# Attention with a routed expert layer on one core: softmax division moved behind the values product, expert tiles and weight conversion in another order

**Profiler page.** One profiled execution on the slowest core, in us unless ns is written; L12 is line 12 of the kernel. 1 busy time (PEld: TensorE's weight loads), 2 busy tenths in 40 slices (PEclk: granted clock), 3 DMA queues, 4 the chain that ended last, 5 costly groups with the idle time before them and its releaser, 6 DMA issues.

```text
span 10393.7 us, 163648 instructions
## 1 busy us (share of the span) xinstructions
PE 9359.3 (90%) x44592; PEld 7746.9 (75%) x44593; DVE 6757.1 (65%) x11583; ACT 4642.3 (45%) x7714; POOL 5192.8 (50%) x5081
## 2 busy tenths in 40 slices
PE   7788888888888599999999999999999999999998
PEld 5666666666666487888887888888888778878787
DVE  7777777777777465566655556656656555655555
ACT  6666666666666233333333333333333333333333
POOL 2333333333333465566655555656656555655554
PEclk9999999998999799999999999999999999999999
DMA  1111111010110355454554455545554454544454
GB/s 72 34 36 34 34 34 36 34 34 30 34 36 31 72 114 120 101 113 109 115 114 109 102 116 117 112 99 112 125 111 107 99 108 99 124 110 103 101 116 93
DMA packets 582616, 884.13 MB, mean 85 GB/s; under 512 B 321809, under 2 KB 395537, under 8 KB 582034
## 3 DMA queue, kind: packets, MB, share of 16 engines
q0 software_dynamic: 209920, 604.72, 26.3%
q1 hardware_dynamic: 372242, 274.31, 10.2%
HBM read 1031.23 MB, written 375.92 MB: 135 GB/s over the span
## 4 chain that ended last, share of the span: by engine, by line
PE 47%; issue 6%; DVE 4%; another core or an unknown queue 3%; DMA 3%; POOL 2%; SPq 1%; ACT 1%; DVEq 0%; POOLq 0%; ACTq 0%
PE bank L1473 33%; PE bank L1494 15%; DVE xT_lo L1384 2%; DMA gu_raw<-in_L_ffn_up_proj 1%; POOL xg L1266 1%; DMA out_rows<-rows_out,entry_now 1%; DVE gu_lo L1390 1%; DVE xT L1379 1%; DVE h L1402 0%; DMA xg<-xn_rows,gather_row 0%; ACT gu_hi L1312 0%; DVE h_hi L1405 0%; POOL out_rows L1278 0%; DVE h_lo L1407 0%
## 5 line engine op out<-in xcount | busy, mean ns | idle before, releaser
L1266 POOL DMA_INDIRECT xg<-xn_rows,gather_row x2304 | 2922.2, 1268 | 2774.4 <-DVE xT L1379 2110.6
L1473 PE MATMUL bank<-xT_hi,gu_hi 128*128 128x512 f32 (+2 forms) x6912 | 2595.2, 375 | 256.9 <-DVE xT_lo L1384 216.0
L1473 PE MATMUL bank<-xT_hi,gu_lo 128*128 128x512 f32 (+2 forms) x6912 | 2567.6, 371 | 3.6 <-issue 3.5
L1473 PE MATMUL bank<-xT_lo,gu_hi 128*128 128x512 f32 (+2 forms) x6912 | 2568.8, 372 | 1.5 <-issue 1.5
L1473 PEld LDWEIGHTS bank<-xT_hi,gu_hi 128*128 128x128 f32 x6912 | 1313.7, 190 | 485.2 <-DVE xT_lo L1384 177.9
L1323 ACT ACTIVATE gated<-bank 128x512 f32<-128x512 f32 x432 | 258.4, 598 | 2948.6 <-PE bank L1473 2887.4
L1473 PEld LDWEIGHTS bank<-xT_hi,gu_lo 128*128 128x128 f32 x6912 | 1314.9, 190 | 169.7 <-issue 5.0
L1473 PEld LDWEIGHTS bank<-xT_lo,gu_hi 128*128 128x128 f32 x6912 | 1316.5, 190 | 160.9 <-issue 1.2
L1494 PE MATMUL bank<-d_hi,h_hi 128*128 128x512 f32 x3162 | 1252.1, 396 | 97.6 <-DVE h_lo L1407 95.8
L1494 PE MATMUL bank<-d_lo,h_hi 128*128 128x512 f32 x3162 | 1240.6, 392 | 0.0
L1494 PE MATMUL bank<-d_hi,h_lo 128*128 128x512 f32 x3162 | 1239.2, 392 | 0.0
(11 more groups left out here) (161 smaller groups left out, 15624.1 us busy)
## 6 DMA issues: line engine op xcount, KB each, us to landing
gu_raw<-in_L_ffn_gate_proj SPq DMA_DIRECT2D x576, 384.0 KB
gu_raw<-in_L_ffn_up_proj SPq DMA_DIRECT2D x576, 384.0 KB
d_raw<-in_L_ffn_down_proj SPq DMA_DIRECT2D x144, 1536.0 KB
xg<-xn_rows,gather_row POOLq DMA_INDIRECT x2304
x_t<-in_x SPq DMA_DIRECT2D x64, 512.0 KB
out_rows<-x SPq DMA_DIRECT2D x64, 512.0 KB, 2.6
xn_rows<-xn SPq DMA_DIRECT2D x64, 512.0 KB
entry_in<-slot_table SPq DMA_DIRECT2D x580, 4.0 KB
```

What stands on the lines that cost most here:

```text
L1266: pool.indirect_dma_start(out=xg[:, m, :], out_offset=None, in_=quarter_rows, in_offset=bass.IndirectOffsetOnAxis(ap=gather_row[:, m:m + 1 ...
L1473: last = nc.tensor.matmul(bank[:, 0:cols], w[:, c, n, j * P:(j + 1) * P], v[:, c, 0:cols], start=(c == 0 and w is gu_hi and v is xT_hi), s ...
```

**Timings so far.**

| | before |
|---|---|
| median of 3 runs | 10366.1 us (10354.91 to 10422.54) |
| profiled execution, its own time | 10395.42 us |
| span of the profile | 10393.7 us |
| TensorE busy over the span | 9359.3 us (90%) |
| VectorE, ScalarE, GpSimd busy | 6757.1, 4642.3, 5192.8 us |
| mean granted TensorE clock | 0.962 |

**Reference program.**

```python
x = x + cross_attention(layernorm(x), ctx)      # x: 16 x 512 x 1024 fp32, ctx: 16 x 512 x 256
x = x + experts(layernorm(x))                   # both layernorms without weights, eps 1e-5

# cross_attention: 16 heads of 64, 4 groups of 4 heads that share keys = values = a slice of ctx
scores = einsum('bghsd,bgtd->bghst', q, k) / sqrt(64)
probs  = softmax(scores, axis=-1)
out    = einsum('bghst,bgtd->bghsd', probs, v)  # then @ Wc.T + bc

# experts: 32 experts, the 8 largest of a softmax over router logits, their weights made to sum to 1
w0 = ragged_dot(sorted_rows, gate_proj, group_sizes)   # 1024 -> 384
w1 = ragged_dot(sorted_rows, up_proj, group_sizes)     # 1024 -> 384
expert_out = ragged_dot(silu(w0) * w1, down_proj, group_sizes)   # 384 -> 1024, weighted and summed per token
```

**Change tried.** In attention the exponentials are transposed undivided. VectorE takes the reciprocals of four heads at once and turns them with a transpose of 32x32 squares; SyncE stores them in DRAM and reads them back spread over 64 partitions; GpSimd multiplies the sum of the values product (128x256 for a group of four heads) with them, and the hi and lo parts are made of that. GpSimd's work is dealt out over the heads, a step of its square-root iteration takes two instructions and not three, the rows of x are loaded two tiles ahead, and the transposes of the next tile's queries stand one head later.

In the expert stage the tiles with fewer columns are an expert's first ones. The table rows that scale the output are loaded between the gate and the up weights, and a wait for the down weights at the end of SyncE's loop is gone. The conversions of the first third of gate and up stay ahead of a tile's first product; those of the other two thirds follow in the next turn of the loop. The activated half of the output rows is interleaved anew with the splitting of the next rows.

```diff
-            ACT_HEADS = (1, 4, 9, 13)
+            INVERT = {4 * g + 2: g for g in range(G)}
             OUT_SUM = {0: (1, 2), 4: (1, 3), 8: (0, 0), 12: (0, 1)}
             OUT_SPLIT = {h + 1: back_group for h, back_group in OUT_SUM.items()}
...
-            NEXT_STATS, NEXT_NORM, NEXT_SPLIT, NEXT_QUERIES = (1, 2), 5, 6, (8, 9, 10, 11)
+            NEXT_STATS, NEXT_NORM, NEXT_SPLIT, NEXT_QUERIES = (1, 2), 5, 6, (9, 10, 11, 12)
...
+            SCATTERS = {8: (0,), 11: (1,), 12: (2,), 13: (3, 4), 14: (5, 6), 15: (7,)}
...
+                def widen_inverse(i, g):
+
+                    n = G * i + g
+                    hold(inverse_turned, n + 1)
+                    wait(sp, inverse_wide, 32 * n)
+                    for k in range(P // BLOCK):
+                        heads = slice(BLOCK * k + GROUP_HEADS * g, BLOCK * k + GROUP_HEADS * (g + 1))
+                        sp.dma_start(inv_dram[g % 2, :, BLOCK * k:BLOCK * (k + 1)], inv_turned[g % 2][heads, :]
+                                     ).then_inc(inverse_stored, 16)
+                    hold(inverse_stored, 64 * n + 64)
+                    wait(sp, onorm_ready, n - 1)
+                    for r in range(2):
+                        sp.dma_start(inv_wide[g % 2][HEAD_DIM * r:HEAD_DIM * (r + 1), :, :],
+                                     inv_dram[g % 2].rearrange("(a two) q -> two a q", two=2)[r:r + 1, :, :].to_broadcast([HEAD_DIM, 2, P])
+                                     ).then_inc(inverse_wide, 16)
...
+                    if not (isinstance(t.i, int) and t.i >= TILES - 2):
+                        load_x(t.i + 2, (t.s + 2) % SC)
...
+                    for g in range(G):
+                        widen_inverse(t.i, g)
+
+                for n in range(2):
+                    load_x(n, n)
...
+                    at, to, grown = ROOT, ROOT2, 1.0
                     for n in range(NEWTON_STEPS):
-                        last = n == NEWTON_STEPS - 1
-                        step(pool.tensor_scalar(column(ERR), column(ROOT), column(ROOT), column(VAR), ALU.mult, ALU.mult))
-                        step(pool.tensor_scalar(column(FIX), column(ERR), -0.5, 1.5, ALU.mult, ALU.add))
-                        step(pool.tensor_scalar(column(SCALE if last else ROOT), column(FIX), column(ROOT),
-                                                scale if last else None, ALU.mult, *((ALU.mult,) if last else ())))
-                    pool.tensor_scalar(column(SHIFT), mv[:, 0:1], column(SCALE), -1.0, ALU.mult, ALU.mult).then_inc(signal, 1)
+                        step(pool.tensor_scalar(column(ERR), column(at), column(at), column(VAR), ALU.mult, ALU.mult))
+                        step(pool.tensor_scalar(column(to), column(ERR), -3.0 * grown * grown, column(at), ALU.add, ALU.mult))
+                        at, to, grown = to, at, -2.0 * grown ** 3
+                    pool.tensor_scalar(column(SCALE), column(at), scale / grown, None, ALU.mult).then_inc(signal, 1)
+                    pool.tensor_scalar(column(SHIFT), mv[:, 0:1], column(at), -scale / grown, ALU.mult, ALU.mult).then_inc(signal, 1)
...
+                def normalise_out(i, g):
+
+                    n = G * i + g
+                    hold(osum_ready, 2 * n + 2)
+                    hold(inverse_wide, 32 * n + 32)
+                    hold(otlo_ready, n)
+                    pool.tensor_tensor(o_norm[:, :, :], o_sum[:, :, :], inv_wide[g % 2][:, :, :], ALU.mult
+                                       ).then_inc(onorm_ready, 1)
...
+                def scatter(j, ks):
...
+                    for h in range(H):
+                        if h in OUT_SUM and (t.back1 or not OUT_SUM[h][0]):
+                            normalise_out(t.i - OUT_SUM[h][0], OUT_SUM[h][1])
+                        if h == 2 and t.next:
+                            factors1(t.i + 1)
+                        if h == 6 and t.next:
+                            queries_lo(t.i + 1, t.next_s)
+                        if h in SCATTERS and t.back2:
+                            scatter(t.i - 2, SCATTERS[h])
+                        if h == 10 and t.back1:
+                            factors2(t.i - 1)
...
                     wait(act, pt_done, H * i + h - 3)
+                    if h % GROUP_HEADS == 0:
+                        wait(act, inverse_ready, G * (i - 1) + h // GROUP_HEADS + 1)
...
-                    act.wait_ge(osum_ready, 2 * (G * i + g) + 2)
+                    act.wait_ge(onorm_ready, G * i + g + 1)
...
-                    act.activation(oT_hi[:, 2 * g:2 * g + 2, :], o_sum[:, :, :], ACT.Copy).then_inc(othi_ready, 1)
+                    act.activation(oT_hi[:, 2 * g:2 * g + 2, :], o_norm[:, :, :], ACT.Copy).then_inc(othi_ready, 1)
...
-                        if h + 1 in ACT_HEADS:
-                            normalise_probs(i, h + 1)
                         copy_probs_hi(i, h)
                         if h + AHEAD < H:
...
-                def invert(i, h):
-                    dve.wait_ge(exp_ready, H * i + h + 1)
-                    dve.reciprocal(row_inv[:, h:h + 1], row_sum[:, h:h + 1]).then_inc(inverse_ready, 1)
-
-                def normalise_probs(i, h):
-                    if h in ACT_HEADS:
-                        return
-                    dve.wait_ge(inverse_ready, H * i + h + 1)
-                    dve.tensor_scalar(probs[h % 4][:, :], probs[h % 4][:, :], row_inv[:, h:h + 1], None, ALU.mult
-                                      ).then_inc(probs_ready, 1)
+                def invert(i, g):
+                    heads = slice(GROUP_HEADS * g, GROUP_HEADS * (g + 1))
+                    dve.wait_ge(exp_ready, H * i + GROUP_HEADS * (g + 1))
+                    dve.reciprocal(row_inv[:, heads], row_sum[:, heads]).then_inc(inverse_ready, 1)
+                    dve.wait_ge(inverse_ready, G * i + g + 1)
+                    wait(dve, inverse_stored, 64 * (G * i + g - 1))
+                    dve.transpose(inv_turned[g % 2][:, :], row_inv[:, :]).then_inc(inverse_turned, 1)
...
                 def sum_out(i, g):
 
                     dve.wait_ge(olow_copied, G * i + g + 1)
-                    wait(dve, otlo_ready, G * i + g)
+                    wait(dve, onorm_ready, G * i + g)
...
-                        if h + 2 < H:
-                            invert(i, h + 2)
-                        elif t.next:
-                            invert(i + 1, h + 2 - H)
-                        if h + 1 < H:
-                            normalise_probs(i, h + 1)
-                        elif t.next:
-                            normalise_probs(i + 1, 0)
+                        if h in INVERT:
+                            invert(i, INVERT[h])
...
                 def transpose_probs(i, h):
-                    if h in ACT_HEADS:
-                        pe.wait_ge(probs_ready_act, len(ACT_HEADS) * i + ACT_HEADS.index(h) + 1)
-                    else:
-                        before = sum(k not in ACT_HEADS for k in range(h))
-                        pe.wait_ge(probs_ready, (H - len(ACT_HEADS)) * i + before + 1)
+                    pe.wait_ge(exp_ready, H * i + h + 1)
...
-            do(dve.tensor_reduce(pairs[:, :], spared[:, :, 1:LESS:2], AX.X, ALU.add))
-            do(dve.tensor_tensor(whole[:, :], tiles[:, :], halves[:, :], ALU.subtract))
-            do(dve.tensor_tensor(mark0[:, 0, :], whole[:, :], pairs[:, :], ALU.add))
-            do(dve.tensor_tensor(mark0[:, 1, :], tiles[:, :], pairs[:, :], ALU.subtract))
-            do(dve.tensor_scalar(mark[:, :, :], mark0[:, :, :], 0.0, None, ALU.max))
+            do(dve.tensor_reduce(mark[:, 1, :], spared[:, :, 1:LESS:2], AX.X, ALU.add))
+            do(dve.tensor_tensor(mark[:, 0, :], halves[:, :], mark[:, 1, :], ALU.subtract))
...
-            do(dve.tensor_tensor(past[:, :, :], index[:, :].unsqueeze(1).to_broadcast([P, 2, SCHED_COLS]),
-                                 tile_mark[:, :, :], ALU.subtract))
-            do(dve.tensor_scalar(smaller[:, :, :], past[:, :, :], 0.0, None, ALU.is_ge))
-            do(dve.tensor_scalar(over[:, :, :], past[:, :, :], 0.0, None, ALU.max))
+            do(dve.tensor_tensor(smaller[:, :, :], index[:, :].unsqueeze(1).to_broadcast([P, 2, SCHED_COLS]),
+                                 tile_mark[:, :, :], ALU.is_lt))
+            do(dve.tensor_tensor(over[:, :, :], index[:, :].unsqueeze(1).to_broadcast([P, 2, SCHED_COLS]),
+                                 tile_mark[:, :, :], ALU.min))
...
-            def load_gate_up(t):
-                e, only = expert_of(t)
-                wait(sp, gulo_ready, MC * t)
-                for n, w in enumerate(weights_v):
-                    for k in range(KQ):
-                        sp.dma_start(gu_raw[k * QUAD:(k + 1) * QUAD, n, :, :],
-                                     w[bass.ds(e, 1), k, :, :, :].rearrange("e r c m -> r (e c) m"), **only
-                                     ).then_inc(gu_loaded, 16)
-
-            def load_down(t):
-                e, only = expert_of(t)
```

(133 more changed lines are left out.)

70 lines of the change are left out of this document (27 added, 43 removed).

**Outcome.** The kernel now needs 6.3% more time.

| | before | after |
|---|---|---|
| median | 10366.1 us | 11029.1 us |
| lowest to highest | 10347.4 to 10422.5 | 10988.4 to 11054.7 |
| profiled execution, its own time | 10395.4 us | 10922.1 us |
| mean granted TensorE clock | 0.962 | 0.939 |
| start of the trace to the first gate product (attention) | 3488.5 us | 3261.5 us |

The change made the kernel slower: 1.0632 times the kernel before, 95% interval 1.0612 to 1.0652. The two stages moved in opposite directions, attention by -227 us and the experts by +754 us. The forecast was 9906 us. The profiled execution after took 10922.1 us, 1% under the median of the timed ones, so the trace shows a little less than the whole loss.

What follows compares the result with a forecast made beforehand. Both stages were taken as bounded by TensorE with gaps; 10366 less 270 us in attention and 190 us in the expert stage gave 9906 us, range 9740 to 10110 us.

Steps and rivals of the forecast that it cites:

- The expert term: Expert stage: TensorE gaps ahead of first gate (173 us) and down (89 us) products more than half removed, -190 us.
- The two remedies named: Expert stage: earlier loads, table rows before up weights, and a full tile before each expert change; over half of 262 us.
- The attention term: Attention: TensorE waits ahead of probability and query transposes shrink, 315 us over 64 tiles, counted as -270 us.
- The reservation: Attention: GpSimd's product late, ScalarE stalls all heads, costs 640 us, time about 10550 us; chance of slower 0.05.

**Why the forecast was wrong.**

The kernel was forecast at 9906 us and took 11029.1 us, against 10366.1 us before, a ratio of 1.063. The forecast took 270 us off in attention and 190 us off in the expert stage.

**Main cause.** The loss comes from the new order of VectorE and ScalarE in the expert stage: two thirds of the gate and up conversions moved to the start of the next turn, ahead of the down conversions, and the output rows mixed anew with the splitting of rows. With that order alone put back as before, and all else of the change kept (early gathers, loads, short tiles first, attention), the kernel took 10145.8 us beside 10758.5 us of the kernel before on the same chip (0.943, interval 0.940 to 0.945); the whole change measured 1.035 (1.031 to 1.038) on a chip where the kernel before took 10791.5 us. The loss shows in the trace as idle time of TensorE in the expert stage, 301 us before and 933 us after; 560 us of the difference are waits ahead of the first down product (98 us before, 658 after).

**How the time is lost.** The expert rows are worked in tiles; each has four scatters to the output and three blocks of gate and up products. The moved conversions begin with the fourth scatter of a tile. VectorE runs two of 2.29 us and three of 1.2 us back to back, and the scatter, 1.75 us otherwise, takes 9.4 us and ends 1.4 us behind them. 64 of 576 scatters took over 5 us, none before, one with the order put back. SyncE waits for the scatter, so its next loads fall in the sixteen gathers of GpSimd; and in these tiles TensorE's signal for the third gate and up block reaches ScalarE late: in all 64 tiles with a slow scatter (580 us in sum), and in 46 of the 80 others (83 us). In sum it was over 1 us late 110 times in 144, 663 us, against 8 times and 47 us before. With the order put back it was late in 29 of 32 tiles whose last scatter ended over 11 us into the tile and in none of the 108 others. TensorE then stands (8.5 us in the tile at 6030 us), and resumes at the lower clock level (granted clock 0.50), with 0.63 us a matmul instead of 0.39.

The slow scatters bear on the Trainium skill, page "SBUF — State Buffer", section "SBUF: two separate sides". It describes a port pair that GpSimd shares with VectorE instructions in a 2-port mode, or with two SBUF inputs against a GpSimd instruction that reads SBUF; the pair is held for a whole instruction while the other engine waits. For the 2-port mode it has DMAs issued from GpSimd come late, as their descriptors cannot be written. The conversions have two SBUF inputs, and the trace agrees that the scatter is held up beside them: 9.37 us instead of 1.75 us, behind all five. The Trainium skill, same page, section "Who interferes with whom", has such a two-input instruction not stall a DMA, and marks the reason as inferred; that does not fit the 9.37 us, and the measurement decides. The Trainium skill, in the first of these sections, also has the pair go to whoever starts first. The trace cannot settle this: a scatter recorded 0.24 us ahead of the first conversion went through in 1.76 us, but of 78 recorded within 0.07 us ahead, 64 were held up and 14 took 1.5 to 1.6 us. That the port pair is the cause is argued from this, and no run shows it.

**Most of the late signals need the early gathers and the new order together.** With the gathers held until the third signal had come, and nothing else changed, the wait ahead of the first down product was 35 us, the slow scatters 4, and the ratio 0.983 (0.979 to 0.987). With early gathers and none of the rest, put into the kernel before, it ran 10139.0 us beside 10791.5 us, 0.939 (0.936 to 0.942), with one slow scatter and the third block late 7 times, 26 us in sum. With all of the change but the new order it was late 29 times, 186 us in sum, against 663 us. And with the new conversions but later gathers (four transposes moved back) no third signal was late, yet the ratio was 1.035: TensorE waited 447 us for a weight conversion queued on VectorE behind output rows. The new order of conversions thus loses in two ways, and which of them shows depends on when the gathers run.

**The expert term (-190 us) is the step that failed.** The forecast put TensorE's gaps ahead of the gate and of the first down product, 262 us, at the changes of the expert, and took more than half of them off for earlier loads and for full tiles ahead of each change; it set nothing against that. In the trace the expert stage grew from 6905 to 7659 us. Both gaps grew. The place was also read wrongly: worked out from the trace before, 79 of 90 us ahead of the down product lie in an expert's last tile, but of 178 us ahead of the gate product (from the fourth tile on) 129 lie in tiles that are neither an expert's last nor its first. Those depend on when the gathers run: they were 292 us in the kernel with the attention part alone, whose expert code is that of before, and 13 us in the kernel before with early gathers, both on slower chips. The two remedies named did not decide the time either: with the old order of loads put back the ratio was 1.048 (1.043 to 1.052), beside 1.035 for the whole change on another chip, so the new order of loads is not the cause; with the short tiles last again it was 1.023 beside 1.035 for the whole change, so short tiles first cost about 1%. The forecast put no price on what the moved conversions run beside, although the diff put five two-input VectorE instructions in one stretch at the start of a tile, just behind the output rows that the fourth scatter waits for. It passed also over the one part that pays: all eight transposes ahead of the second hidden product, which let GpSimd's gathers start some 8 us earlier in a tile. Alone they gave 6% on a chip where the kernel before took 10791.5 us; 10139.0 us is only 2.2% under the 10366.1 us of the first chip, where that part was not run.

**The attention term (-270 us) named the right waits, but its size is near by luck.** The first gate product came 227 us earlier. The waits ahead of the transposes of the probabilities and of the queries fell from 266 to 25 us in a stretch of 2700 us, which is 302 us over 64 tiles. The forecast had 315 us and a tile of about 47 us; the 3296 transposes of the stretch, 64 a tile, make a tile 52 us and the two waits 331 us. It set 45 us aside for waits that come back. Some 260 us came back, ahead of the scores product (24 to 160 us in the stretch) and of the values product (28 to 117 us). What made up for it was not in the forecast: other waits of TensorE fell, and its work took 42.0 us a tile instead of 42.9, at a granted clock of 0.95 instead of 0.93. With the attention part alone the kernel took 10590.2 us beside 10768.5 us, 0.984 (0.980 to 0.988).

**The reservation was about the wrong place.** The strongest way to a slower kernel was thought to be GpSimd's product in attention, late behind its other work, with ScalarE stalled. It waited 19 us for the reciprocals and ScalarE 11 us for it, in 2700 us. The slower outcome came from the stage that the reservation did not touch, and the chance of 0.05 for slower rested on having looked at one stage only.

**What stays open.** Why a signal of TensorE arrives late in a run of gathers is not settled. A late last scatter, and SyncE's loads in the gathers that follow from it, go with it: with a load of SyncE within 1 us of the third block's end the signal was late 62 times in 62, without one 48 times in 80 and mostly by about 1 us (kernel after). But the kernel before with early gathers had 39 tiles with a last scatter as late, and the signal was late in 7 of them only; of its 40 tiles with such a load near the signal it was late in 5. So neither is enough by itself, and nor is a slow scatter: with four transposes moved back 67 scatters were slow and no third signal was late. No run separated the slow scatter from the shift of SyncE's loads, nor the conversions' new place from the new mixing of rows, which were put back together. The kernel before takes 4% longer on the other chips, and the kernel after only 1%. The traces place this in the expert stage: its code as before took 7273 us on such a chip and 6905 us on the first, with more idle time ahead of the gate product. Why is not explained.

**What to carry to other kernels.**

Moving vector instructions with two SBUF inputs in an instruction order is also moving them against GpSimd's indirect DMAs; read in the trace which scatter or gather runs at the new place, and what waits for it. When one change bundles several orders, value each by itself: here one move (transposes early, gathers early) gave 6% on its chip, and another part of the same bundle turned all of it and more into a loss. Before a gap is put down to an event, count in which tiles it lies. Where a wait names a releaser that had long ended, or "remote", compare the end of the work waited for with the start of the waiter before believing the name.

**What the runs showed of the hardware.**

- TensorE's signal for the third gate and up block reached ScalarE up to 14 us after the last matmul, in the kernel after only in a run of sixteen gathers and from the fifth gather on (110 times over 1 us). With four transposes moved back the end of the block fell in the second to fourth gather 141 times, and no signal was late. With the gathers held until the signal 143 of 144 came within 0.04 us. In the kernel before 8 were late, at the start of a run or outside one.
- SyncE's loads of a register followed each other at 1.38 us in a run of gathers and at 0.64 us outside (medians of 326 and 391, kernel after). With the order of conversions put back and SyncE's program the same, it was 0.66 us in a run and 0.65 us outside, so gathers alone do not slow them.
- A gather took 1.01 us alone and, in one tile, 3.04 us when a conversion of 2.29 us on VectorE ran beside it (kernel before with early gathers). The mean of all gathers was 1.27 us in the kernel before, with the conversions among them, and 1.04 us in the kernel after, with most conversions elsewhere.
- TensorE came back after a stop of 8.5 us at the lower of its two levels (granted clock 0.50, 1.2 GHz; 0.63 us a matmul of 512 columns instead of 0.39 at 2.4 GHz).
- A scatter of GpSimd that began 0.03 to 0.06 us ahead of five two-input conversions on VectorE took 9.37 us and ended 1.4 us behind the last, 64 times; 14 that began as close took 1.5 to 1.6 us.
